# Weights quantised during the first feed-forward tile, and the inner layer norm summed on VectorE

## What was changed

In phase 1 ScalarE now also loads the two matrices in 64 pieces of 512 KB, one after the other into one buffer, and adds up their absolutes, two pieces in each half tile; the sums stay in a buffer that both phases share. The sigmoid has two buffers instead of three.

Phase 2 takes both totals from them with one matmul. The first tile of x is loaded first. The weights then come through two buffers, the first matrix in slices of 512 hidden columns, and VectorE quantises them between the pairs of the first tile, two pieces ahead of it and the other 14 within; TensorE waits for each piece. The column sums come behind the first projection chunk of the first tile.

In every tile ScalarE squares the pairs, and VectorE adds each pair and its squares to two float32 accumulators of 128x1024, folds them once at the end of the first matrix, and TensorE makes both sums with two float32 matmuls behind the first projection chunk. The 64 bf16 matmuls with ones are gone, and the scaling no longer waits for TensorE.

```diff
--- before.py
+++ after.py
...
@@ -382,7 +386,7 @@
                 e.wait_ge(woc, EC)
             e.drain()
             e.tensor_tensor(out=rw[t % 2][:, h * HW:(h + 1) * HW], in0=nm[:, :],
-                            in1=sg[u % 3][:, :], op=ALU.mult).then_inc(rws, 1)
+                            in1=sg[u % 2][:, :], op=ALU.mult).then_inc(rws, 1)
 
         def norm_out(t):
             e.wait_ge(r2, t + 1)
@@ -502,10 +506,10 @@
             key = ("r", t, h)
             e.wait_ge(pg, GROUP[key] + 1)
             u = 2 * t + h
-            if u >= 3:
-                e.wait_ge(rws, u - 2)
-            e.drain()
-            e.activation(out=sg[u % 3][:, :], in_=bank(key), func=AF.Sigmoid).then_inc(evg, 1)
+            if u >= 2:
+                e.wait_ge(rws, u - 1)
+            e.drain()
+            e.activation(out=sg[u % 2][:, :], in_=bank(key), func=AF.Sigmoid).then_inc(evg, 1)
 
         def out_o(t, h):
             key = ("o", t, h)
@@ -545,6 +549,22 @@
             e.drain()
             e.activation(out=dn[:, :], in_=dn[:, :], func=AF.Exp, scale=-1.0).then_inc(rec, 1)
 
+        def w_in(k):
+            if k < 32:
+                src = dr["WfcT"].ap()[128 * (k // 4):128 * (k // 4 + 1),
+                                      D * (k % 4):D * (k % 4 + 1)]
+            else:
+                src = dr["WprT"].ap()[128 * (k - 32):128 * (k - 31), :]
+            e.dma_start(out=wab[:, :], in_=src).then_inc(d_wab, 16)
+
+        def w_abs(k):
+            e.wait_ge(d_wab, 16 * (k + 1))
+            e.activation(out=wab[:, :], in_=wab[:, :], func=AF.Abs, accum_out=wsum[:, k:k + 1])
+            if k + 1 < WSUM_COLS:
+                e.drain()
+                w_in(k + 1)
+
+        w_in(0)
         for j in range(-4, NU + 3):
             i, odd = divmod(j, 2)
             if 0 <= j - 1 < NU:
@@ -557,9 +577,12 @@
                     out_o(i - 1, 1)
                 if 0 <= j < NU:
                     exps(j)
+                    w_abs(2 * j)
                 if 0 <= i + 1 < NT:
                     out_k(i + 1, 1)
                     out_v(i + 1, 1)
+                if 0 <= j < NU:
+                    w_abs(2 * j + 1)
             else:
                 if 0 <= i - 2 < NT:
                     rstd2(i - 2)
@@ -696,44 +722,55 @@
     c2 = A.alloc("p2_c2", 128, EC, F32)
     c4 = A.alloc("p2_c4", 128, EC * 4, F32)
     on1 = A.alloc("p2_ones_d", 128, 128, BF16)
-    onh = A.alloc("p2_ones_h", 128, 128, BF16)
+    onh = A.alloc("p2_ones_h", 128, 128, F32)
     onf = A.alloc("p2_ones_f", 128, 128, F32)
     eps = A.alloc("p2_eps", 128, 1, F32)
-    wsum = A.alloc("p2_wsum", 128, 8, F32)
-    wtot = A.alloc("p2_wtot", 128, 1, F32)
+    wsum = dr["wsum"]
+    wtot = A.alloc("p2_wtot", 128, 2, F32)
     thr = A.alloc("p2_thr", 128, 4, F32)
-    tile_base = A.off
-    wst = [A.alloc(f"p2_wst{i}", 128, 4096, F32) for i in range(8)]
-    junk = A.alloc("p2_wlt", 128, 4096, BF16)
-    A.off = tile_base
-    xin = [A.alloc(f"p2_xin{i}", 128, EC * TT, F32) for i in range(2)]
+    x0in = A.alloc("p2_xin0", 128, EC * TT, F32)
+    wst0_at = A.off
+    x1in = A.alloc("p2_xin1", 128, EC * TT, F32)
+    xin = [x0in, x1in]
     xb = A.alloc("p2_xb", 128, EC * TT, BF16)
     sqx = A.alloc("p2_sqx", 128, EC * TT, BF16)
     xln = A.alloc("p2_xln", 128, EC * TT, BF16)
     hb = A.alloc("p2_hb", 128, HC * TT, BF16)
     h2 = [A.alloc(f"p2_h2_{i}", 128, 2 * TT, BF16) for i in range(4)]
+    wst1_at = A.off
     zt = A.alloc("p2_z", 128, EC * TT, F32)
+    junk_at = A.off
     tmp = [A.alloc(f"p2_tmp{i}", 128, 2 * TT, F32) for i in range(2)]
+    acc1 = A.alloc("p2_h_acc", 128, 2 * TT, F32)
+    acc2 = A.alloc("p2_sq_acc", 128, 2 * TT, F32)
     var1 = A.alloc("p2_var1", 128, TT, F32)
     rs1 = A.alloc("p2_rstd1", 128, TT, F32)
     varh = A.alloc("p2_varh", 128, TT, F32)
     sdh = A.alloc("p2_sdh", 128, TT, F32)
-    e2 = A.alloc("p2_e2", 128, TT, F32)
-    var3 = A.alloc("p2_var3", 128, TT, F32)
+    e2 = varh
+    var3 = var1
     rs3 = A.alloc("p2_rstd3", 128, TT, F32)
+    end_at = A.off
+    wst = []
+    for at in (wst0_at, wst1_at):
+        A.off = at
+        wst.append(A.alloc(f"p2_wst{len(wst)}", 128, 4096, F32))
+    A.off = junk_at
+    junk = A.alloc("p2_wlt", 128, 4096, BF16)
+    A.off = end_at
 
     ring = pb[0:4]
     hm, hq = pb[4], pb[5]
     sm, sq = pb[6], pb[7]
 
     d_ln = sem("p2_ln_in")
-    d_w = [sem(f"p2_w_in{i}") for i in range(8)]
+    d_w = [sem(f"p2_w_in{i}") for i in range(2)]
     d_x = [sem(f"p2_x_in{i}") for i in range(2)]
     d_st = [sem(f"p2_x2_stored{i}") for i in range(2)]
     init = sem("p2_init")
-    wabs = sem("p2_w_abs_sum")
     wred = sem("p2_w_reduced")
     wbc = sem("p2_w_total")
+    thrs = sem("p2_thresholds")
     tern = sem("p2_w_ternary")
     colmm = sem("p2_colsum_mm")
     colok = sem("p2_colsums")
...
@@ -778,23 +817,31 @@
     def sync(e):
         e.dma_start(out=lnw[:, :], in_=dr["lnw"].ap()).then_inc(d_ln, 16)
         e.dma_start(out=lnb[:, :], in_=dr["lnb"].ap()).then_inc(d_ln, 16)
-        for p in range(8):
-            e.dma_start(out=wst[p][:, :],
-                        in_=dr["WfcT"].ap()[128 * p:128 * (p + 1), :]).then_inc(d_w[p], 16)
-        for p in range(8):
-            e.wait_ge(tern, p + 1)
-            e.dma_start(out=ap3(wst[p], 0, [[4096, 128], [D, 4], [1, D]]),
-                        in_=dr["WprT"].ap().rearrange("(c p) d -> p c d", p=128)
-                        [:, 4 * p:4 * p + 4, :]).then_inc(d_w[p], 16)
-        e.wait_ge(d_ln, 32)
-        e.wait_ge(tern, 16)
-        for i in range(NT):
+        def x_in(i):
             s, t0 = place(i)
             if i >= 2:
                 e.wait_ge(d_st[i % 2], 16 * (i // 2))
             e.dma_start(out=v3(xin[i % 2]),
                         in_=chunk_view(dr["x1"], s, t0, TT)).then_inc(d_x[i % 2], 16)
+
+        x_in(0)
+        for k in range(16):
+            if k >= 2:
+                e.wait_ge(tern, k - 1)
+            if k < 8:
+                e.dma_start(out=ap3(wst[k % 2], 0, [[4096, 128], [TT, EC], [1, TT]]),
+                            in_=dr["WfcT"].ap().rearrange("(c p) h -> p c h", p=128)
+                            [:, :, TT * k:TT * (k + 1)]).then_inc(d_w[k % 2], 16)
+            else:
+                e.dma_start(out=ap3(wst[k % 2], 0, [[4096, 128], [D, 4], [1, D]]),
+                            in_=dr["WprT"].ap().rearrange("(c p) d -> p c d", p=128)
+                            [:, 4 * k - 32:4 * k - 28, :]).then_inc(d_w[k % 2], 16)
+        e.wait_ge(d_ln, 32)
+        e.wait_ge(tern, 16)
+        for i in range(1, NT):
+            x_in(i)
         for b in range(2):
+            e.wait_ge(d_w[b], 128)
             e.wait_ge(d_x[b], 16 * (NT // 2))
 
     def gpsimd(e):
@@ -819,32 +866,47 @@
             e.drain()
             e.tensor_tensor(out=lo, in0=src[:, :], in1=hi, op=ALU.subtract)
         e.drain().then_inc(init, 1)
-        for m, dest in ((0, wfq), (1, wpq)):
-            e.wait_ge(wabs, 8 * (m + 1))
-            e.tensor_reduce(out=wtot[:, :], in_=wsum[:, :], axis=AX.X, op=ALU.add).then_inc(wred, 1)
-            e.wait_ge(wbc, m + 1)
-            e.tensor_scalar(out=thr[:, 0:1], in0=pb[m][:, 0:1], scalar1=0.5, scalar2=0.5e-6,
-                            op0=ALU.mult, op1=ALU.add)
-            e.tensor_scalar(out=thr[:, 1:2], in0=pb[m][:, 0:1], scalar1=-0.5, scalar2=-0.5e-6,
-                            op0=ALU.mult, op1=ALU.add)
-            e.drain()
-            for p in range(8):
-                e.tensor_scalar(out=junk[:, :], in0=wst[p][:, :], scalar1=thr[:, 1:2],
-                                scalar2=None, op0=ALU.is_lt)
-                e.drain()
-                e.scalar_tensor_tensor(out=dest[:, 4096 * p:4096 * (p + 1)], in0=wst[p][:, :],
-                                       scalar=thr[:, 0:1], in1=junk[:, :], op0=ALU.is_gt,
-                                       op1=ALU.subtract, saturate=False).then_inc(tern, 1)
-                e.drain()
-        e.wait_ge(colmm, 1)
-        e.tensor_copy(out=c4[:, :], in_=pb[2][:, 0:4 * EC])
-        e.drain()
-        q4 = [ap3(c4, k, [[4 * EC, 128], [4, EC]]) for k in range(4)]
-        e.tensor_tensor(out=c2[:, :], in0=q4[2], in1=q4[3], op=ALU.add)
-        e.tensor_tensor(out=nc1[:, :], in0=q4[0], in1=q4[1], op=ALU.add)
-        e.drain()
-        e.tensor_scalar_mul(out=nc1[:, :], in0=nc1[:, :], scalar1=-1.0)
-        e.drain().then_inc(colok, 1)
+        for m in range(2):
+            e.tensor_reduce(out=wtot[:, m:m + 1], in_=wsum[:, 32 * m:32 * m + 32], axis=AX.X,
+                            op=ALU.add)
+        e.drain().then_inc(wred, 1)
+        e.wait_ge(wbc, 1)
+        for m in range(2):
+            e.tensor_scalar(out=thr[:, 2 * m:2 * m + 1], in0=pb[0][:, m:m + 1], scalar1=0.5,
+                            scalar2=0.5e-6, op0=ALU.mult, op1=ALU.add)
+            e.tensor_scalar(out=thr[:, 2 * m + 1:2 * m + 2], in0=pb[0][:, m:m + 1], scalar1=-0.5,
```

(163 more changed lines are left out.)

## The program it belongs to

```python
def _absmean_core(W):
    gamma = jnp.mean(jnp.abs(W)) + EPS
    Ws = W / gamma
    Wq = jnp.sign(Ws) * jnp.minimum(jnp.round(jnp.abs(Ws)), 1.0)
    return (Wq, gamma)

def _L0_ffn_ref(x, W_fc, ln_w, ln_b, W_proj):
    h = jnp.einsum('btd,hd->bth', x, absmean(W_fc))
    h = jax.nn.gelu(h, approximate=False)
    h = layernorm(h, ln_w, ln_b)
    return jnp.einsum('bth,dh->btd', h, absmean(W_proj))

x = x + _layernorm(_L0_attn_ref(_layernorm(x), ...))
x = x + _layernorm(_L0_ffn_ref(_layernorm(x), ...))
```

## Baseline

| what | value |
|---|---|
| time, median of 3 | 4056.57 us (4053.75 to 4110.06) |
| profiled execution | 4055.91 us, span 4054.4 us of the slowest core (the 8 cores 4021.0 to 4054.4 us) |
| busy over the span | PE 76%, DVE 55%, ACT 45%, POOL 8% |
| phase 1 | 0 to 926 us; of 300 us (400 to 700) DVE is busy 285.41, PE 235.84, ACT 202.40; granted clock 0.86 |
| from the start of phase 2 to the column sums | 926 to 1123 us |
| 880 to 1090 us | PE busy 12.94, DVE 108.90, ACT 76.86; granted clock 0.52 |
| first tile of phase 2 | its first matmul of the first matrix at about 1151 us, the end of its projection at about 1283 us |
| 1320 to 1430 us | PE busy 108.51 of 110, DVE 50.72, ACT 35.62; granted clock 1.00 |

### One profiled run, no edit

How to read it: one execution, slowest core, us unless ns; L and a number is a source line. 1 busy time by engine, 2 the same in 40 slices (tenths; PEclk the granted TensorE clock), 3 DMA queues, 4 the chain that set the end, 5 groups by cost and what they waited for, 6 DMA issues and landing times. The chain is left out here.

```text
span 4054.4 us, 48556 instructions; the slowest of 8 cores (4021.0 to 4054.4 us)
## 1 busy us (share of the span) xinstructions
PE 3061.2 (76%) x16242; PEld 1594.4 (39%) x16454; DVE 2223.2 (55%) x2677; ACT 1823.1 (45%) x2347; POOL 314.1 (8%) x661
## 2 busy tenths in 40 slices
PE   2778777760079999999998599936777856678784
PEld 2666666640034444444443244412233322233331
DVE  3999999973823444445443556533543426444435
ACT  3666666663223333333331122205565744457670
POOL 0000000000000000000000011012210003211100
PEclk8988888875589999999999799966888877788897
DMA  9244444227310111011100744252011130110201
GB/s 200 55 74 74 74 74 74 48 32 234 109 41 1 42 42 42 1 42 42 42 1 21 169 129 130 79 163 77 28 66 67 31 120 21 64 67 28 69 30 53
DMA packets 144063, 278.98 MB, mean 69 GB/s; under 512 B 8144, under 2 KB 84208, under 8 KB 142800
## 3 DMA queue, kind: packets, MB, share of 16 engines
q0 software_dynamic: 60896, 124.20, 13.0%
q1 hardware_dynamic: 82928, 151.66, 12.7%
HBM read 214.75 MB, written 96.73 MB: 77 GB/s over the span
## 5 line engine op out<-in xcount | busy, mean ns | idle before, releaser
L1831 ACT ACTIVATE p_pt<-pd 128x1024 bf16<-128x1024 f32 (+1 forms) x640 | 549.8, 894 | 425.1 <-PE pd L1890 420.9
L1076 PE MATMUL pd<-p_xln,p_wfq 128*128 128x512 bf16 x2006 | 460.3, 381 | 15.9 <-DVE p_xln L869 13.7
L1890 PE MATMUL pd<-p_q,p_k 65*128 65x512 bf16 (+3 forms) x1280 | 381.5, 384 | 119.5 <-ACT p_pt L1831 83.5
L1909 PE MATMUL pd<-p_pt,p_vse 128*128 128x512 bf16 (+3 forms) x1249 | 368.3, 380 | 136.4 <-POOL p_pt L1663 127.5
L1095 PE MATMUL pd<-p_hb,p_wpq 128*128 128x512 bf16 x2008 | 443.5, 379 | 9.6 <-DVE p_z L925 7.4
L1076 PEld LDWEIGHTS pd<-p_xln,p_wfq 128*128 128x128 fp8e4 x2048 | 201.0, 98 | 257.6 <-issue 17.8
L991 ACT ACTIVATE p_hb<-pd 128x512 bf16<-128x512 f32 x256 | 150.1, 597 | 336.8 <-PE pd L1076 336.6
L1095 PEld LDWEIGHTS pd<-p_hb,p_wpq 128*128 128x128 fp8e4 x2048 | 199.8, 98 | 250.8 <-issue 10.7
L617 PE MATMUL pd<-p_xk,p_wk 128*128 128x256 bf16 x1024 | 156.6, 327 | 170.0 <-DVE p_xk L349 170.0
L911 DVE TENSOR_TENSOR p_h<-p_hb 128x1024 bf16<-128x1024 bf16 x128 | 88.3, 690 | 299.9 <-PE pd L1060 213.2
L1720 DVE TENSOR_TENSOR p_ot<-pd,p_rc 64x512 bf16<-64x512 f32 x128 | 88.1, 688 | 294.1 <-ACT p_rc L1841 293.6
(11 more groups left out here) (262 smaller groups left out, 5120.1 us busy)
## 6 DMA issues: line engine op xcount, KB each, us to landing
p_xin<-x SPq DMA_DIRECT2D x16, 2048.0 KB, 11.8
p_xin<-x SPq DMA_DIRECT2D x16, 1024.0 KB
x<-x SPq DMA_DIRECT2D x16, 1024.0 KB, 13.2
x<-p_o_scaled POOLq DMA_DIRECT2D x32, 512.0 KB, 7.5
p_wst<-WfcT SPq DMA_DIRECT2D x8, 2048.0 KB, 16.1
p_wst<-WprT SPq DMA_DIRECT2D x8, 2048.0 KB, 9.0
x<-p_xin POOLq DMA_DIRECT2D x8, 2048.0 KB, 8.1
p_x2t<-x POOLq DMA_DIRECT2D x8, 2048.0 KB, 8.4
```

The lines of the kernel that those rows point to most:

```text
L1076: ins = e.matmul(ring[c % 4][:, :], wfq[:, ec * HFF + c * 128: ec * HFF + c * 128 + 128], xln[:, ec * TT:(ec + 1) * TT], start=(ec == 0), ...
L1831: e.activation(out=ptb[G % 4][:, 0:w], in_=sc[G % 2][:, 0:w], func=AF.Exp).then_inc(pex, 1)
L1890: ins = e.matmul(sc[G % 2][:, c0:c0 + w], kst[k % 3][0:65, km * 128:(km + 1) * 128], qst[k % 4][0:65, q0:q0 + w], start=True, stop=True)
L1909: ins = e.matmul(ob[h % 2][:, q0:q0 + w], vse[:, km * VW + off: km * VW + off + 128], ptb[G % 4][:, c0:c0 + w], start=(g == 0 and c0 == 0) ...
```

## A guess before measuring

VectorE was taken to bound the first phase and TensorE the full tiles, until VectorE's additions hold it up. 4057 + 22 - 70 + 112 = 4121 us; predicted 4120 us, range 4065 to 4165.

## On the chip

Slower: a run takes 1.3% more time than it did.

The changed kernel takes 4107.07 us (median of 4 runs) against 4055.16 us (median of 4 runs of the kernel before). The ratio is 1.0127, with a 95% interval of 1.0104 to 1.015: slower, by 1.0 to 1.5%. Some runs of this study were disturbed, so the ratios, which leave those runs out, are the measure, and beside them the profiled execution of each kernel.

A forecast was written before the change was run, and what follows sets the result against it.

The forecast's parts named there:

- three terms: Whole kernel: +22 us in the first phase, -70 us at the start of the second, +112 us in seven full tiles.
- Phase 1: First phase: ScalarE's sums of absolutes, one right ahead of the denominator, cost +1.4 us on 16 tiles, +22 us.
- The even spread: First phase: the same +1.4 us assumed on each of 16 tiles.
- The start of phase 2 to the end of its first tile: Second phase's start: Abs passes leave the path, quantisations stay in series on VectorE; 357 us become about 287, -70 us.
- the sum: First tile's stage: loads, first norm, 112 us quantisation, 49 us additions, column sums, seven projection chunks; about 287 us.
- The seven full tiles: Second phase after its first tile: 132.35 us tiles become 149; six times +17, once +10, +112 us.
- The walk through the order of the engines: Full tile: last scaling at 84 us, first projection chunk held 15 us, next tile's norm sums at 104, tile 147 us.
- The prediction's tile: Full tile: 13.8 us of matmuls lost, some 2 us of fp32 gained; 147 us, 149 with a clock drop.
- clock and float32 terms: Full tile: clock drop behind the gap takes 147 to 149 us; fp32 matmuls add some 2 us on TensorE.
- The price of the addition: Full tiles, VectorE: each float32 addition like the 1.22 us row, two plus the scaling making a 3.04 us pair.
- The other side: Full tiles: additions at 0.69 us, VectorE keeps up, tiles 120 us, time 3925 us; faster by over 2%: 0.07.

## Looking back

### Why the prediction was right

The main cause of the loss of 1.27% (interval of the ratio 1.0104 to 1.015) is that a full tile of the feed-forward block which TensorE bounded, 132.4 us with TensorE busy 131.3, became one that waits for VectorE's float32 additions and takes 150.3 us. The change has two halves: the weights are quantised in a stream during the first tile, and the sums for the inner layer norm move from TensorE to VectorE. With the sums put back on TensorE, so that only the streaming was left, the kernel took 3961.3 us, a ratio of 0.979, and its tiles stayed at 132.4 us. With the kernel before given the new sums and nothing else it took 4163.2 us, a ratio of 1.027, with tiles of 150.3 us. With nothing changed but the accumulators' type, float32 to bf16, which brings an addition from 1.22 to 0.69 us, the changed kernel took 3995.0 us and its tiles 136 us.

The prediction named 4120 us, 4065 to 4165, from three terms; 4107 was measured. Each term can be held against the traces of core 4:

- Phase 1 was to lose 22 us, 1.4 us for each of 16 tiles, since a sum of absolutes on ScalarE stands right ahead of the denominator that VectorE waits for. It lost 26.4 us. The place was right: VectorE's waits for that denominator grew from 12.2 to 31.1 us over the phase. The even spread was not. About 10.6 us are lost by the first store of a tile (202.7 against 213.2 us): some 3.5 by the time the weights of the output projection are ready (the first loads end later; that the new stream delays them is likely and was not tested), 4 more in the wait of 5.5 us for the first denominator, and 3 in places that were not followed. Afterwards a tile loses 0.1 to 1.9 us, and the last but one loses 4.8. A piece holds ScalarE longer than the 1.4 us assumed, for two reasons. The load of the next piece is issued there too. And with one buffer ScalarE has to wait until its own piece has landed: 25.8 us in 17 waits over the phase, the longest, 4.3 us, right ahead of a denominator at the end, for which VectorE then waited 3.0 us.

These waits over phase 1, first before, then after (waiter, releaser, total us, times, longest):

```profile
DVE p_num L376 <- ACT p_den L546: 12.2, 15, 1.4
```

```profile
DVE p_num L380 <- ACT p_den L550: 31.1, 17, 5.5
...
ACT p_w_abs L562 <- DMA p_w_abs<-WprT: 15.3, 9, 4.3
...
ACT p_w_abs L562 <- DMA p_w_abs<-WfcT: 10.5, 8, 1.6
```

- The start of phase 2 to the end of its first tile was to fall from 357 to 287 us. It fell from 355.7 to 273.6. The mechanism was right: VectorE is busy 151.3 of the 160 us from 1000 to 1160, and from the first quantisation to the end of the last it takes 164 us, where the sum had 161 for quantisations, additions and scalings in series. What was mis-sized is the rest. The sum left 126 us for loads, first norm, column sums and seven projection chunks; they took 40.5 us ahead of the first quantisation and 68.9 behind the last, 109 together.
- The seven full tiles were to lose 112 us, 17 each and 10 in the last. They lost 117, 18 each and 10 in the last. The walk through the order of the engines gave the last scaled pair at 84 us after the tile's start, the norm sums of the next tile at 104 and the tile at 147 plus 2 for the clock; the trace has 84, 108 and 150.3.

How the 18 us of a tile come about, in the second tile: 64 small matmuls less are -13.8 us at the 0.216 us pitch. The float32 pair is +3.5 us, itself at the lower clock. TensorE's waits grew from 1.0 to 21.8 us, +20.8. What is left, about 8 us, is other work at 1.2 GHz: the granted clock of the tile is 0.90, where it was 1.00, and 0.52 in the stretch in which TensorE gets two matmuls every 3 us. The prediction's tile had 2 us for the float32 pair, for which it had no row, 2 us for the clock and 26 us of idle time (147 - 132.4 + 13.8 - 2, an estimate from its own sum). So its clock and float32 terms were too small by 6 and 1.5 us and its idle time too large by 5 or 6: that the tile came out within 2 us is in part luck.

With bf16 accumulators the two float32 matmuls start 0.94 us apart in the second tile, where the granted clock is 1.00, in the changed kernel 1.84. The clock fell while TensorE was fed a pair of matmuls at a time and was back at 1.00 in the stretch of the last chunks (1350 to 1378 us). The Trainium skill (TensorE: Matmul & The Clock Gate, "What's actually happening") says that the throttled clock is the default and activity releases it. The trace agrees.

The price of the addition was the step on which everything hung. It was taken from a row of the kernel before with one bf16 input and float32 output, 1.22 us, and the additions took 1.22 us. The other side had additions at the 0.69 us of the bf16 squares, VectorE keeping up, tiles of 120 us and 3925 us. With both accumulators in bf16 the additions did take 0.69 us, and that was a gain, a ratio of 0.988. But the tiles took 136 us: the waits for the Gelu and for the casts, 9.3 us together, and slow matmuls behind them stay, and that estimate left them out.

The Trainium skill (VectorE: DVE Perf Modes, "The perf-mode tier table") gives an operation with two input tensors twice the rate when all is bf16 and only the plain rate in float32. The runs agree, with 0.69 against 1.22 us for the same 1024 elements, though the 1.22 us addition has one bf16 and one float32 input, which the table does not list.

The late inner variance is the second part. The inner sums come behind the first projection chunk, ScalarE waits for them and only then casts the next tile of x, and TensorE waits 5.8 us for the casts. With these casts moved ahead of ScalarE's wait, and nothing else, the tiles took 142.8 us and the kernel was level with the one before (ratio 0.9985, 0.9938 to 1.0031).

The two halves do not add up: 0.979 and 1.027 make 1.006, and the kernel with both measured 1.0127. The traces show where: the median start of phase 3 moved by -84 us with the streaming alone, by +117 us with the sums alone and by +62 us with both, 29 us more than the two together. That lies in the first tile. There VectorE has 112 us of quantisation and the additions come in series with it: phase 2 up to the end of the first tile takes 243.9 us with the streaming alone and 273.6 with both, while the sums alone leave it at 355.3 (355.7 before).

Open: the span moved by 51 us in the median of the cores and the start of phase 3 by 62. The last two phases, unchanged, took 10 us less in the median. They take 1793 to 1795 us in the three kernels that have both halves and 1803 to 1804 in the three that have at most one, so this is no single execution's chance, but no run shows the reason. Without it the prediction's sum, +64 us, fits the +62 us of the phases that it spoke of. That close a fit is luck in part: on core 4 its three terms were off by +4, -12 and +5 us, and these errors nearly cancel.

### What to carry to other kernels

Work taken from a full engine is worth its time only up to the first place where another engine, given the replacement, comes last. Here 13.8 us of matmuls were traded for 39 us of additions on VectorE, which gave up 11 us of squares for them. It had had 35 us of work while TensorE ran the first matrix, so it came to 35 - 11 + 39 = 63 us in a stage for which TensorE needs 59, and it stood another 19 us waiting for ScalarE's squares. Lay the new work out in program order within the stage that has to hand over, with the waits of the other engines, rather than compare busy shares: VectorE was busy 88 of 151 us in the slow tile. Try the halves of a change separately: one half here was worth 2%, and the other took more than that back.

### What the runs showed of the hardware that was not expected

- A stall is dearer than its idle time. TensorE lost about 8 us in each 150 us tile by working at 1.2 GHz around its waits (granted clock 0.52 in 1300 to 1317 us, 0.90 over the tile), on top of the 21 us that it stood still longer.
- A load issued from ScalarE's queue takes part of its time. One piece, the sum of 1024 elements per partition with the issue of the next load, kept the next instruction back by 1.77 us, of which the Abs is 1.06; ScalarE's timeline after shows it:

```profile
752.64 1.06 ACT L562 ACTIVATE p_w_abs<-p_w_abs 128x1024 f32<-128x1024 f32 x1
753.60 0.19 ACT L562 ACTIVATION_READ_ACCUMULATOR p_w_abs<-p_w_abs 128x1 f32 x1
753.85 0.33 ACTq L558 DMA_DIRECT2D p_w_abs<-WprT  x1
754.41 1.28 ACT L548 ACT_TABLE_LOAD   x1 [0.61 <-issue]
```
